# Regrouping the last five layer-normalized tiles of a gated graph network kernel

## The edit

The last two groups become ranks 11, 12 and ranks 13, 14, 15. The stages of the first of them start in the last slot: stage 0 after row_stats(12) and before candidate(79), stage 1 after candidate(79), stages 2 and 3 ahead of minus_change(79), 4 and 5 ahead of new_state(79), 6 to 9 beside the statistics of rank 13, and 10 and 11 beside the finishing of rank 15. The statistics of 15 and 14 follow, then the second chain. After it twelve graphs are normalized, five on VectorE, four on ScalarE and three on GpSimd, where there were eight (four, two, two).

```diff
-    NORM_BATCHES = [(0, 5), (5, 11), (11, 14), (14, 16)]
+    NORM_BATCHES = [(0, 5), (5, 11), (11, 13), (13, 16)]
...
-    TAIL_DVE = {11: (), 12: (), 13: (), 14: (0, 1), 15: (0, 1)}
-    TAIL_ACT = {11: (0, 1), 12: (0, 1), 13: (0, 1), 14: (2,), 15: (2,)}
-    TAIL_POOL = {11: (2, 3), 12: (2, 3), 13: (2, 3), 14: (3,), 15: (3,)}
+    TAIL_DVE = {11: (), 12: (), 13: (0, 1), 14: (0, 1), 15: (0,)}
+    TAIL_ACT = {11: (0, 1), 12: (0, 1), 13: (2,), 14: (2,), 15: (1, 2)}
+    TAIL_POOL = {11: (2, 3), 12: (2, 3), 13: (3,), 14: (3,), 15: (3,)}
...
-                    sp.wait_ge(s_norm_dve, rank - 13)
+                    sp.wait_ge(s_norm_dve, rank - 12)
...
-            act.wait_ge(s_norm_dve, 2)
+            act.wait_ge(s_norm_dve, 3)
...
+            early, late = len(NORM_BATCHES) - 2, len(NORM_BATCHES) - 1
             for s in range(END):
...
                 else:
                     row_stats(12, (0, 1, 2, 3))
+                    norm_stage(early, 0)
...
                 candidate(s)
+                if s == STEPS - 1:
+                    norm_stage(early, 1)
                 if s >= 1:
                     new_state(s - 1)
...
+            for i in (2, 3):
+                norm_stage(early, i)
             minus_change(END - 1)
+            for i in (4, 5):
+                norm_stage(early, i)
             new_state(END - 1)
-            row_stats(13, (0, 1, 2, 3))
-
-            early, late = len(NORM_BATCHES) - 2, len(NORM_BATCHES) - 1
+
             for b in range(PER_TILE):
-                norm_stage(early, b)
+                norm_stage(early, 6 + b)
+                row_stats(13, (b,))
+            for b in range(PER_TILE):
+                if 10 + b < CHAIN_STAGES:
+                    norm_stage(early, 10 + b)
                 finish(15, (b,))
             for b in range(PER_TILE):
-                norm_stage(early, PER_TILE + b)
                 row_stats(15, (b,), finished=True)
-            for b in range(PER_TILE):
-                norm_stage(early, 2 * PER_TILE + b)
-                row_stats(14, (b,))
+            row_stats(14, (0, 1, 2, 3))
             for i in range(CHAIN_STAGES):
                 norm_stage(late, i)
-            for rank in (14, 15):
+            for rank in (13, 14, 15):
                 dve.wait_ge(s_rstd, NORM_BATCH_OF[rank] + 1)
```

## The program it belongs to

```python
A = (adj != 0)
h = x
for l in range(5):
    m = einsum('bnd,de->bne', h, weight[l])
    agg = einsum('bij,bid->bjd', A, m)
    r, z = sigmoid(i_r + h_r), sigmoid(i_z + h_z)   # i = agg @ w_ih.T + b_ih, h_* = h @ w_hh.T + b_hh
    n = tanh(i_n + r * h_n)
    h = (1 - z) * n + z * h
y = x + h * mask
out = (y - mean(y)) / sqrt(var(y) + 1e-5)           # over the 128 channels
```

## Baseline

| | |
|---|---|
| time, median of 3 runs | 392.32 us (392.22 to 392.66) |
| the profiled execution's own time | 391.95 us |
| its span in the trace | 389.4 us |
| PE busy | 364.2 us (94%) |
| DVE busy | 315.1 us (81%) |
| ACT busy | 288.3 us (74%) |
| POOL busy | 241.3 us (62%) |

### Profiler output for the unedited kernel

How to read it: one execution, slowest core, us unless ns; L and a number is a source line. 1 busy time by engine, 2 the same in 40 slices (tenths; PEclk the granted TensorE clock), 3 DMA queues, 4 the chain that set the end, 5 groups by cost and what they waited for, 6 DMA issues and landing times.

```text
span 389.4 us, 6838 instructions
## 1 busy us (share of the span) xinstructions
PE 364.2 (94%) x2173; PEld 189.4 (49%) x2173; DVE 315.1 (81%) x624; ACT 288.3 (74%) x492; POOL 241.3 (62%) x265
## 2 busy tenths in 40 slices
PE   3599999999999999999999999999999999999950
PEld 1255555555555555555555555555555555555520
DVE  7767779989889878888778887778887888877786
ACT  2577776778878778888887777787888767776753
POOL 1455554457565567656756466887766645588673
PEclk9699999999999999999999999999999999999995
DMA  8765444665455554455522332254433223334314
GB/s 242 159 116 129 109 109 108 128 123 131 109 116 129 116 128 109 110 121 127 106 54 56 65 73 55 54 114 95 92 83 55 54 56 73 64 56 111 93 41 135
DMA packets 119250, 38.94 MB, mean 100 GB/s; under 512 B 85680, under 2 KB 119088, under 8 KB 119216
## 3 DMA queue, kind: packets, MB, share of 16 engines
q1 hardware_dynamic: 118688, 38.26, 46.2%
q10 hardware_dynamic: 528, 0.26, 0.2%
HBM read 13.34 MB, written 4.19 MB: 45 GB/s over the span
## 4 chain that ended last, share of the span: by engine, by line
PE 89%; DVE 4%; POOL 3%; issue 2%; DMA 1%; ACT 0%; SPq 0%; DVEq 0%; ACTq 0%; POOLq 0%
PE P_r L317 9%; PE P_r L318 9%; PE P_r L319 9%; PE P_z L319 9%; PE P_z L318 9%; PE P_z L317 9%; PE P_agg L329 5%; PE P_agg L331 5%; PE P_hn L318 4%; PE P_hn L319 4%; PE P_hn L317 4%; PE P_in L319 4%; PE P_in L318 4%; PE P_in L317 4%; PE P_T L345 1%
## 5 line engine op out<-in xcount | busy, mean ns | idle before, releaser
L787 POOL TENSOR_TENSOR e_sb<-z_sb,hT 128x512 f32<-128x512 f32 x80 | 101.8, 1272 | 121.6 <-ACT z_sb L425 121.6
L425 ACT ACTIVATE z_sb<-P_z,bias_rz,scale 128x512 f32<-128x512 f32 x80 | 62.2, 778 | 69.1 <-PE P_z L319 69.0
L792 POOL TENSOR_TENSOR h_parts<-hT,h_parts 128x512 f16<-128x512 f32 x80 | 92.6, 1158 | 16.6 <-ACT h_parts L455 15.8
L548 DVE SCALAR_TENSOR_TENSOR t_sb<-P_hn,scale,r_sb 128x512 f32<-128x512 f32 x80 | 60.1, 751 | 47.2 <-ACT r_sb L434 47.0
L533 DVE SCALAR_TENSOR_TENSOR P_in<-z_sb,P_in 128x512 f32<-128x512 f32 x80 | 55.6, 694 | 18.0 <-ACT P_in L439 17.6
L434 ACT ACTIVATE r_sb<-P_r,bias_rz,scale 128x512 f32<-128x512 f32 x80 | 62.3, 778 | 7.2 <-PE P_r L319 5.1
L439 ACT ACTIVATE P_in<-P_in,columns_sb,scale 128x512 f32<-128x512 f32 x80 | 59.7, 746 | 4.1 <-DVE P_in L554 3.2
L540 DVE SCALAR_TENSOR_TENSOR hT<-P_in,scale,e_sb 128x512 f32<-128x512 f32 x80 | 59.4, 742 | 0.3 <-POOL e_sb L787 0.3
L559 DVE TENSOR_TENSOR g_lo<-P_agg,g_hi 128x512 f16<-128x512 f32 x80 | 54.5, 681 | 1.6 <-ACT g_hi L446 1.6
L554 DVE TENSOR_TENSOR P_in<-P_in,t_sb 128x512 f32<-128x512 f32 x80 | 55.3, 691 | 0.0
L455 ACT CAST h_parts<-hT 128x512 f16<-128x512 f32 x80 | 48.9, 611 | 0.1
(11 more groups left out here) (108 smaller groups left out, 690.0 us busy)
## 6 DMA issues: line engine op xcount, KB each, us to landing
hT<-in_xT SPq DMA_DIRECT2D x16, 256.0 KB, 3.2
adj_sb<-in_adj SPq DMA_DIRECT2D x16, 256.0 KB, 3.9
nodes<-in_x SPq DMA_DIRECT2D x16, 256.0 KB, 3.1
out_h<-nodes SPq DMA_DIRECT2D x15, 256.0 KB, 2.5
h_nodes<-h_parts SPq DMA_TRANSPOSE x80, 3.1
w_sb<-in_w_T SPq DMA_DIRECT2D x1, 384.0 KB, 3.4
wT_sb<-in_weightT SPq DMA_DIRECT2D x1, 320.0 KB, 4.1
out_h<-nodes ACTq DMA_DIRECT2D x1, 256.0 KB, 2.7
```

Of the source, the lines that this page charges most:

```text
L425: nc.scalar.activation(z_sb[step % 2][:, :], P_z[:, :], ACT.Sigmoid, bias=column(bias_rz, 1), scale=scale_col(step, OUT)).then_inc(s_zsig, 1)
L548: nc.vector.scalar_tensor_tensor(out=t_sb[step % 2][:, :], in0=P_hn[:, :], scalar=scale_col(step, BHN), in1=r_sb[step % 2][:, :], op0=ALU. ...
L787: nc.gpsimd.tensor_tensor(e_sb[step % 2][:, :], z_sb[step % 2][:, :], hT[TILE[step]][:, :], ALU.mult).then_inc(s_e, 1)
L792: nc.gpsimd.tensor_tensor(lo(h_parts[buf(step)]), hT[TILE[step]][:, :], hi(h_parts[buf(step)]), ALU.subtract).then_inc(s_hlo, 1)
```

## On the chip

Change in run time: +0.49%.

The changed kernel took 395.03 us (median of four runs, 394.83 to 395.19), the kernel before 392.49 (392.22 to 392.86) in the same comparison; the ratio on record is 1.0049, 95% interval [1.0031, 1.0067]. That ratio stands for 1.9 us; the two medians themselves differ by 2.54 us, a ratio of 1.0065, near the upper end of the interval. The change made the kernel slower, and by more than the range of the prediction allowed.

A forecast was written before the change was run, and what follows sets the result against it. The last 16 us were taken as one VectorE chain, then normalizing, then stores. Gain 1.1 and loss 0.65 end the chain about 0.45 us earlier; normalizing (0.5 more) and a third store make net +0.5: 392.7 us, range 391.7 to 393.6.

The forecast's parts named there:

- the price of stage 0: Last slot, ahead of candidate(79) on VectorE: stage 0 of the first chain was to take 0.5 us, as in the second chain.
- a gain of 1.1: VectorE from new_state(79) to the late chain: 4.7 us instead of 5.8, as stages 0 to 5 leave it.
- the prediction's first term: Last slot: the added stages put new_state(79) at 376.95 instead of 376.28, a loss of 0.65 us.
- Normalizing twelve graphs: Behind the late chain: twelve graphs instead of eight, on ScalarE, VectorE and GpSimd, take 0.5 us more.
- three stores behind one chain: At the end: three stores instead of two wait for the late chain and land near 389.5, against 388.97.
- The prediction's net of 0.5 us: Whole end of the kernel: earlier late chain, longer normalizing and one more store together make it 0.5 us slower.
- the stages cost this by their place or by depending on fresh statistics: Rival for the experiments, stages ahead of the candidate: with operands in PSUM, time stays about 395.0 us; no chance given.
- The tail alone: Rival for the experiments, behind the late chain: twelve graphs and three stores cause the loss, about 395.0 us; no chance given.

## Review

### Why the prediction was wrong

The prediction was 392.7 us (range 391.7 to 393.6), most likely no change; measured were 395.03 against 392.49, a ratio of 1.0049 [1.0031, 1.0067]. Stretches below are counted in the traces, most of them from the start of the last reset_hidden (the operation just before the statistics of rank 12). The late chain is the one over the last group of tiles.

**The main cause.** Small VectorE operations with all of their tensor operands in SBUF waited for GpSimd's 1.26 us operations to end. Ahead of the last candidate, square_sum and mean_sum of 128x8 took 1.17 and 1.29 us, one for the residual of rank 13 and one for z*h of the last step, which GpSimd runs back to back there; later one more, half, took 1.14 us beside the residual of rank 14. With the second operand of each two-tensor stage read from a PSUM bank instead, same place, order and size, these took 0.15 to 0.17 us and the kernel 392.60 us, 0.9987 [0.9974, 1.0000] of the kernel before. Between the ratios 1.0049 and 0.9987 lie 2.4 us, as much as the change lost (1.9 us by its ratio, 2.5 by the medians). In the traces, too, the last stretch shrank by 2.5 us, from 20.06 to 17.5.

**What failed: the price of stage 0.** Stage 0 of the early chain, three small operations, was moved ahead of the last candidate. The prediction gave it 0.5 us, "as in the second chain" (the late chain of the kernel before), and expected the last new_state 0.65 us later. In that chain no full-width GpSimd operation runs beside stage 0. Ahead of the candidate it cost 376.40 - 374.01 = 2.4 us. So the last new_state came 2.5 us later against reset_hidden (6.49 instead of 4.03 us). The row that could have told was there: the early chain's square_sum in the kernel before took 0.52 us where that of the late chain took 0.17, and it ended at 377.85 + 0.52 = 378.37, within 0.05 us of GpSimd's residual of rank 14 (377.06 + 1.26 = 378.32):

```profile
377.06 1.26 POOL L809 TENSOR_TENSOR nodes<-plain,nodes 128x512 f32<-128x512 f32 x1 [0.88 <-ACT plain L471]
```

The prediction read that row as the cost of a stage that would go away, not as a wait that the stage can meet again in its new place.

**What it missed behind new_state.** From the last new_state to the late chain the prediction had 4.7 us, a gain of 1.1 from the stages that leave this stretch; measured were 5.60 and a gain of 0.17. The missing 0.9 is the wait in half, 1.14 us instead of 0.15. With the operands in PSUM the stretch took 4.8 us.

**What held.** Without those waits the prediction's first term was near: with the operands in PSUM the last new_state came 0.75 us later, against 0.65 predicted. That is partly luck, since about 0.5 us there was itself a wait: the one stage left in SBUF took 0.66 us instead of 0.17. Normalizing twelve graphs took 0.45 us more (1.72 against 1.27), predicted 0.5; three stores behind one chain made the end 0.5 us longer (3.6 against 3.1), as predicted. With the regrouping alone, the stages left where they had been, the kernel took 393.78 us, 1.0020 [1.0007, 1.0033] of before: mainly these two. A term that the prediction did not have helps a little: the late chain took 2.66 us instead of 2.95, with ranks 11 and 12 no longer normalized beside it; where they were, after the regrouping alone, it took 3.18. With the operands in PSUM the terms all but cancel, as predicted: 0.75, 0.45 and 0.4 us lost, 0.95 and 0.29 won. (The prediction's net of 0.5 us on 392.3 is 392.8, not 392.7; that changes nothing.)

**Rivals.** That the stages cost this by their place or by depending on fresh statistics is refuted twice. A single addition on old data, put ahead of the last candidate of the kernel before, took 1.28 us and ended as GpSimd's residual did; and with z*h put ahead of the residual of rank 13 on GpSimd, VectorE's program unchanged, square_sum and mean_sum took 0.17 us and the waits turned up in row_sum (0.58), rstd (1.19) and newton (1.08) instead. That kernel took 395.22 us in its one run: moving the waits did not remove them. The tail alone is refuted as the cause, since the kernel with PSUM operands has the same tail.

**A rule that the traces bear out.** The Trainium skill, page "SBUF — State Buffer", section "SBUF: two separate sides", says that VectorE and GpSimd share a port pair, that an operation of VectorE in a mode that uses two ports, or with two SBUF inputs, needs it (the latter only against a GpSimd operation that reads SBUF), and that whoever starts first holds it for the whole instruction. For two SBUF inputs the traces agree: candidate and new_state, with one operand in PSUM, ran beside GpSimd in 0.68 and 0.74 us; the small ones with both in SBUF ended with GpSimd's; and gap_square, begun 0.02 us ahead of z*h, took 0.15. The one that seems not to fit is mean_sum, whose row begins at 375.10, 0.01 us ahead of z*h, and which was held all the same; but GpSimd's residual ran until 375.15 there, while GpSimd had been idle for 0.96 us ahead of the z*h that gap_square met. What the runs themselves show is that the wait depends on where the operands lie and on GpSimd's operation; that it is a port they cannot show.

What stays open: whether the stages in the last slot would pay with the waits gone in a kernel that computes everything. The run with operands in PSUM left out the true standard deviations of two tiles, and its interval ends at no change. The stretches come from one trace of each kernel, and the runs with the added operation and with GpSimd's order swapped were made once.

### What to carry to other kernels

Before a small operation is put into a gap of VectorE, look at what GpSimd does in that gap, and at where the operands lie: with two of them, both in SBUF, it cost the rest of the GpSimd operation that ran, here up to 1.29 us for 0.16 us of work, and everything behind it in VectorE's queue pays. An odd duration of a small operation (0.52 beside 0.17 us) is worth a comparison of its end with the ends on the other engine before it is priced. Moving tiles into the last group lengthens what stands behind the last chain: here three stores instead of two and twelve graphs instead of eight cost about 1 us in the traces.

### What the runs showed of the hardware that was not expected

- The same small operation costs more or less by when GpSimd's ends: 1.28, 1.17, 1.08, 0.58 us for 128x8, each ending 0.02 to 0.03 us behind GpSimd's.
- It can be paid again at once: mean_sum was behind square_sum in the queue, but z*h started at 375.11 while mean_sum, issued at 375.10, still took 1.29 us, until z*h ended. Its row starts 0.01 us sooner than that of z*h, but the residual before it ran until 375.15, so GpSimd was never idle in between. Gap_square, 0.02 us ahead of a z*h that followed 0.96 us of idle GpSimd, went through. That the idle time makes the difference is a reading of these two rows, not tested.
- One tensor operand can be enough: the stage with constants (128x8, int32, SBUF to SBUF) took 0.66 and 1.19 us beside z*h and a residual, and 0.17 with GpSimd idle. It is not so for every such operation: five normalizing operations on VectorE (128x128, also SBUF to SBUF) took 1.42 us beside three of GpSimd's in 1.52. What sets the two apart no run shows.
- Row statistics (128x128 read from SBUF) do not wait: in the kernel before four took 0.86 us beside GpSimd's normalizing, and four took 0.86 us again beside the residual of rank 14.
- Beside GpSimd's shorter operations (128x128, about 0.45 us) the waits are shorter, at most 0.40 us for one small operation: the late chain took 2.95, 3.18 and 3.6 us there and 2.66 with GpSimd idle.
